# The filter's first product and softplus of groups 8 to 15, made in the second layer's edge loop

### Which function is being tuned?

```python
# second layer (L1): attention over edges
h = (x @ W.T).reshape(n, 8, 64)
e = leaky_relu(e_src + e_dst) * (1 + et_emb[edge_type]) * edge_weight[:, None]
alpha = softmax of e over the edges of one dst
out = zeros.at[dst].add(h[src] * alpha[:, :, None])          # loop over 64 tiles of 128 edges
out = layernorm(out + x) * ln_gamma + ln_beta

# third layer (L2): messages weighted by a filter
xs, xv = x[:, :C] @ W_in2f_s, x[:, C:] @ W_in2f_v            # then rows of idx_j
h = softplus(f_ij @ Wf1 + bf1) - log(2)                      # edges x 20 @ 20 x 128
W = (h @ Wf2 + bf2) * rcut_ij[:, None]                       # the filter, one row for each edge
m = products of sj, vj and the direction of r_ij, times columns of W
agg = segment_sum(m, idx_i)                                  # loop over 64 tiles of 128 edges
```

### What was edited?

- `filter_hidden` of groups 8 to 15 goes into the second layer's loop, once in eight tiles; none is left in the third layer's loop.
- `filter_soft` of these groups is cut into `filter_softplus`, `filter_shift` and `filter_high`, and ScalarE makes one of the three behind each of three tiles in a row of the second layer's loop. Its wait on `f_w_ps` stays for groups below 8 only.
- `filter_low` of these groups moves from GpSimd in the third layer to VectorE in the second layer's loop.
- The results lie in `HID` (groups 8 to 11, in the space of `LW`) and in `W2S` (groups 12 to 15) until `filter_tile` reads them in the third layer. The staging buffers `late` of the evicted filter tiles move from `W2S` to `HT`.
- The load of `L3_W1ab` (2048 KB) into `LW` moves from the start of the second layer's loop to tile 32 of the third layer's.
- `filter_tile` and `filter_evict` stay where they were.

```diff
-        LW = sb("LW", [P, 8, C])
+        LW_32 = under("LW_32", 8 * C, F32)
+        HID = sb("HID", [P, 4, 2, GE], F32R)
+        LW = LW_32[:].rearrange("p (k c) -> p k c", k=8)
...
-        late = [W2S_16[:].bitcast(F32)[:, k * C:(k + 1) * C] for k in range(4)]
+        late = [HT_16[:].bitcast(F32)[:, k * C:(k + 1) * C] for k in range(4)]
...
             if g < KP:
                 return [EN[:, g % 2, 2 * k:2 * k + 2].rearrange("p a b -> p (a b)") for k in range(2)]
-            return [HT[:, g % 2, k, 0] for k in range(2)]
+            if g < KP + 4:
+                return [HID[:, g - KP, k] for k in range(2)]
+            return [W2S[:, (g - KP - 4) // 2, (g - KP) % 2 * 2 + k] for k in range(2)]
...
         def loop_group(t):
-            g = KT + (t + 4) // 8
-            return g if t % 8 == 4 and g < NG else None
+            return KP + t // 8 if t % 8 == 4 else None
+        def soft_step(t):
+            return (KP + (t - 6) // 8, (t - 6) % 8) if t >= 6 and (t - 6) % 8 < 3 else None
+        def low_group(t):
+            return KP + t // 8 - 1 if t % 8 == 1 and t > 8 else None
...
         def hidden_bank(g):
-            return bank(7) if g < KT else bank(6)
+            return bank(7)
...
# sync engine
-            if layers > 3:
-                sp.wait_ge(sem("l1_mg_ps"), 1)
-                load(sp, LW[:], d["L3_W1ab"], "L3_W1ab")
...
-                rbf(KT)
-                rbf(KT + 1)
+                for g in range(KP + 2, NG):
+                    rbf(g)
...
                 for t in range(T):
                     if t >= 4:
                         filter_load(t)
-                    if t % 8 == 0 and KT + 2 + t // 8 < NG:
-                        rbf(KT + 2 + t // 8)
+                    if t == T // 2 and layers > 3:
+                        sp.wait_ge(sem("f_w_ps"), (KP + 4) * G)
+                        load(sp, LW, d["L3_W1ab"], "L3_W1ab")
...
# GpSimd, third layer
-                    if g == 0:
-                        for late_g in range(KP, KT):
-                            filter_low(late_g)
                     columns(g, g % 2, g >= 2)
-                    if g == 1:
-                        filter_low(KT)
-                    elif g % 2 == 0 and g and KT + g // 2 < NG:
-                        filter_low(KT + g // 2)
...
# ScalarE
-            def filter_soft(g):
-                hi, _ = filter_hid(g)
+            def filter_softplus(g):
                 act.wait_ge(sem("f_h_ps"), g + 1)
                 if g >= 2:
                     act.wait_ge(sem("f_lo"), g - 1)
                 act.activation(soft[g % 2], hidden_bank(g), ACT.Softplus, bias=bf1[:, 0:1]).then_inc(sem("f_y"), 1)
+            def filter_shift(g):
                 act.wait_ge(sem("f_y"), g + 1)
-                if g >= 2:
+                act.activation(soft[g % 2], soft[g % 2], ACT.Identity, bias=mlog2[:, 0:1]).then_inc(sem("f_ssp"), 1)
+            def filter_high(g):
+                hi, _ = filter_hid(g)
+                if 2 <= g < KP:
                     act.wait_ge(sem("f_w_ps"), (g - 1) * G)
-                act.activation(soft[g % 2], soft[g % 2], ACT.Identity, bias=mlog2[:, 0:1]).then_inc(sem("f_ssp"), 1)
                 act.wait_ge(sem("f_ssp"), g + 1)
                 act.activation(hi, soft[g % 2], ACT.Copy).then_inc(sem("f_hi"), 1)
...
# ScalarE, second layer's loop and behind it
-                        tile(g * G + j, j % 2, not (first and b == 0 and j < 2))
+                        t = g * G + j
+                        tile(t, j % 2, not (first and b == 0 and j < 2))
+                        if soft_step(t) is not None:
+                            (filter_softplus, filter_shift, filter_high)[soft_step(t)[1]](soft_step(t)[0])
...
-                for g in range(KP, KT):
-                    filter_soft(g)
+                filter_high(NG - 1)
                 act.preload_act_table_set("natural_log_exp_and_others")
                 norm("n1o")
...
# ScalarE, third layer's loop
-                        if loop_group(t) is not None:
-                            filter_soft(loop_group(t))
-                filter_soft(KT)
...
# TensorE, second layer's loop and behind it
+                        if loop_group(t) is not None:
+                            filter_hidden(loop_group(t))
...
-                for g in range(KP, KT):
-                    filter_hidden(g)
...
# TensorE, third layer's loop
-                        if loop_group(t) is not None:
-                            filter_hidden(loop_group(t))
...
-                filter_hidden(KT)
...
# VectorE, second layer's loop and behind it
+                        if low_group(t) is not None:
+                            filter_low(low_group(t))
...
                 low(T - 1, 1)
+                filter_low(NG - 1)
```

More of the change, by code:

```diff
@@ L175, in gnn_stack @@
         EN16 = HT_16[:].rearrange("p (t n) -> p t n", t=T)
-        DT16 = [MSG_16, flat(LW).bitcast(BF16)]
+        DT16 = [MSG_16, LW_32[:].bitcast(BF16)]
         ST16 = ST_16[:].rearrange("p (s h e) -> p s h e", s=2, h=NH)
@@ L437, in _ @@
                 sp.wait_ge(sem("l3_tab_ps"), 2)
-                load(sp, LW[:], d["L3_W3"], "L3_W3")
+                load(sp, LW, d["L3_W3"], "L3_W3")
             sp.wait_ge(sem("x_done"), layers)
@@ L464, in onehot_T @@
                 return last
[L467 to L471, removed]
             if layers > 1:
@@ L570, in filter_soft @@
                 act.activation(soft[g % 2], hidden_bank(g), ACT.Softplus, bias=bf1[:, 0:1]).then_inc(sem("f_y"), 1)
+            def filter_shift(g):
                 act.wait_ge(sem("f_y"), g + 1)
-                if g >= 2:
+                act.activation(soft[g % 2], soft[g % 2], ACT.Identity, bias=mlog2[:, 0:1]).then_inc(sem("f_ssp"), 1)
+            def filter_high(g):
+                hi, _ = filter_hid(g)
+                if 2 <= g < KP:
                     act.wait_ge(sem("f_w_ps"), (g - 1) * G)
-                act.activation(soft[g % 2], soft[g % 2], ACT.Identity, bias=mlog2[:, 0:1]).then_inc(sem("f_ssp"), 1)
                 act.wait_ge(sem("f_ssp"), g + 1)
                 act.activation(hi, soft[g % 2], ACT.Copy).then_inc(sem("f_hi"), 1)
+            def filter_soft(g):
+                filter_softplus(g)
+                filter_shift(g)
+                filter_high(g)
             def filter_evict(t):
@@ L836, in filter_hidden @@
                     pe.wait_ge(sem("f_y"), g)
-                if g > KT:
-                    pe.wait_ge(sem("f_ev"), loop_tile(8 * (g - KT) - 5) + 1)
                 pe.matmul(hidden_bank(g), Wf1[:], fT[:, g % 2], start=True, stop=True).then_inc(sem("f_h_ps"), 1)
@@ L848, in filter_tile @@
                     pe.wait_ge(sem("f_ev"), t)
-                    pe.wait_ge(sem("f_y"), min(NG, KT + 1 + (2 * (t - KT * G) + 5) // 8))
                 elif t >= 2:
```

### What does the profiler show before the change?

The page is one execution under the profiler, slowest core; times in us unless marked ns, Lnnn a source line. Parts: engine busy times, 40 slices in busy tenths (PEclk is TensorE's granted clock), DMA queues, the critical chain, the costliest instruction groups (busy, mean ns, idle before and its releaser), DMA issues.

```text
span 1008.2 us, 13631 instructions
## 1 busy us (share of the span) xinstructions
PE 927.0 (92%) x5060; PEld 721.4 (72%) x5060; DVE 662.4 (66%) x1432; ACT 447.4 (44%) x793; POOL 195.9 (19%) x149
## 2 busy tenths in 40 slices
PE   5798998999987899999998599999999999999995
PEld 3566776888865677777765458888888888888862
DVE  8788765577775798888998645455554455544424
ACT  6434233444444767776765223333433333333321
POOL 1000002344425456755662000000000000000000
PEclk9969798899997999999999799999999999999998
DMA  7112123100002333333322200000000000030000
GB/s 272 42 52 88 56 88 126 74 1 1 0 5 84 98 106 116 117 105 114 116 84 74 73 21 12 21 11 11 11 11 11 11 11 11 11 136 1 1 1 21
DMA packets 26599, 55.57 MB, mean 55 GB/s; under 512 B 4302, under 2 KB 4834, under 8 KB 25382
## 3 DMA queue, kind: packets, MB, share of 16 engines
q1 hardware_dynamic: 26534, 54.71, 16.5%
HBM read 37.38 MB, written 17.32 MB: 54 GB/s over the span
## 4 chain that ended last, share of the span: by engine, by line
PE 43%; DVE 10%; ACT 1%; issue 0%; DVEq 0%
PE PS L1105 12%; PE PS L1122 6%; PE PS L1121 6%; PE PS L1120 6%; PE PS L772 3%; PE PS L773 3%; DVE MSG L1576 3%; PE PS L766 2%; PE PS L1108 1%; PE PS L1107 1%; DVE U L1568 1%; DVE U L1563 1%; DVE U L1572 1%; DVE U L1565 1%; PE PS L1185 1%; PE PS L1174 1%
## 5 line engine op out<-in xcount | busy, mean ns | idle before, releaser
L772 PE MATMUL PS<-MSG,EN 128*128 128x512 f32 x512 | 205.0, 400 | 14.9 <-DVE MSG L1576 14.3
L773 PE MATMUL PS<-MSG,EN 128*128 128x512 f32 x512 | 200.5, 392 | 0.0
L772 PEld LDWEIGHTS PS<-MSG,EN 128*128 128x128 f32 x512 | 96.4, 188 | 50.1 <-DVE MSG L1576 29.3
L773 PEld LDWEIGHTS PS<-MSG,EN 128*128 128x128 f32 x512 | 96.6, 189 | 19.3 <-issue 0.2
L727 ACT ACTIVATE MSG<-U 128x512 fp32r<-128x512 f32 x64 | 40.5, 632 | 156.1 <-DVE U L1679 156.1
L1674 DVE TENSOR_TENSOR HT<-U,HT 128x512 fp32r<-128x512 f32 x64 | 44.3, 692 | 97.7 <-ACT U L730 97.7
L1120 PE MATMUL PS<-W2S,HT 128*128 128x512 f32 x256 | 99.6, 389 | 0.0
L1121 PE MATMUL PS<-W2S,HT 128*128 128x512 f32 x256 | 99.6, 389 | 0.0
L1122 PE MATMUL PS<-W2S,HT 128*128 128x512 f32 x256 | 99.6, 389 | 0.0
L1674 DVE TENSOR_TENSOR MSG<-U,MSG 128x512 fp32r<-128x512 f32 x64 | 44.3, 693 | 82.5 <-ACT U L730 82.5
L462 POOL TENSOR_SCALAR ST<-src_row,node_col 128x512 fp32r<-128x512 uint8 x32 | 49.8, 1569 | 229.3 <-PE PS L925 164.3
(11 more groups left out here) (292 smaller groups left out, 1837.7 us busy)
## 6 DMA issues: line engine op xcount, KB each, us to landing
WN<-l_filter_w SPq DMA_DIRECT2D x64, 256.0 KB, 2.6
l_filter_w<-WN SPq DMA_DIRECT2D x32, 256.0 KB, 2.0
l_filter_w<-W2S SPq DMA_DIRECT2D x32, 256.0 KB, 2.0
L<-in_ea64T SPq DMA_DIRECT2D x32, 128.0 KB, 2.7
LW<-in_L_W1ab SPq DMA_DIRECT2D x1, 2048.0 KB, 7.7
WN<-in_L_W SPq DMA_DIRECT2D x2, 1024.0 KB, 5.4
LW<-in_L_W SPq DMA_DIRECT2D x1, 2048.0 KB, 9.9
WN<-in_L_WT SPq DMA_DIRECT2D x1, 1024.0 KB, 7.3
```

The lines of the kernel that those rows point to most:

```text
L772: pe.matmul(o, lhsT, hi, start=start, stop=False, skip_group_check=skip)
L773: return pe.matmul(o, lhsT, lo, start=False, stop=stop, skip_group_check=skip)
```

### How long did it take before?

| | us |
|---|---|
| median of 3 runs | 1010.72 |
| lowest and highest | 1010.17, 1012.48 |
| the profiled execution's own time | 1010.28 |
| its span | 1008.2 |

### What did the forecast say?

The prediction took VectorE to set the third layer's loop's pace and TensorE to bound the second's. Its terms, -15.2 + 9.0 + 1.0 - 1.8 + 0.7 = -6.3 us, led to 1004.4 us, between 999.5 and 1009.5.

### Did it help?

New time over old: 0.9909, so faster.

The changed kernel takes 1001.33 us (median of 4 runs, 999.35 to 1001.81) against 1010.44 us before (median of 4 runs, 1009.77 to 1012.48). The ratio is 0.9909, with a 95% interval of 0.9887 to 0.9931: faster by 9.1 us. The profiled execution took 1001.25 us, its span is 999.5 us.

A forecast was written before the change was run, and what follows sets the result against it.

The forecast's parts named there:

- Third layer's loop, said to give 15.2 us: Third layer's loop: VectorE's waits for ScalarE's softplus passes all go, 13.0 us for five groups plus 2.24 us, 15.2 us saved.
- five tiles with a softplus at 2.6 us each: Third layer's loop: a tile with a softplus takes 5.83 us, one without 3.24 us; five groups give 13.0 us.
- the sixth, at the loop's start: Start of the third layer's loop: VectorE idles 2.24 us on ScalarE for the sixth group, and this goes.
- The product in a loop bound by TensorE, said to cost 1.1 us: Second layer's loop, TensorE busy 20.00 of 20 us: each product is paid in full at 1.1 us, eight make +9.0 us.
- the late scatters: Second layer's loop: scatters that come late, as VectorE has little free time per tile, add an estimated 1 us.
- The norm behind the loop, said to give 1.8 us: Norm behind the second layer's loop: most of its 2.40 us wait for ScalarE goes, -1.8 us.
- VectorE's last low part: Behind the second layer's loop: VectorE's last low part gives back 0.7 us of the gain.
- The way to be slower: Second layer's pipeline breaks, TensorE idle 1.5 us more per group; third loop recovers only 8 us: about 1014 us; slower: 0.09.

### Why was the prediction right, and which of its terms were not?

The prediction said 1004.4 us, between 999.5 and 1009.5; measured are 1001.33 us. Direction and range held, and so did the path: VectorE waits for ScalarE in the third layer's loop, and TensorE pays for the products in the second layer's. The size fell short by 3 us, and one step of the mechanism was incomplete: the prediction laid VectorE's wait to ScalarE's three passes alone and said nothing of ScalarE's own wait ahead of them.

**The main cause.** In the third layer's loop of the kernel before, ScalarE's program put the three softplus passes of a group between the high part of one tile and the next tile's work, at a place where TensorE had not yet made the product that they read. ScalarE stood idle for it 18.8 us over six groups (2.96 us for one in full swing), then worked 2.1 us on the passes, and VectorE, which sets that loop's pace, stood idle 15.1 us for ScalarE. It was the wait that made the passes costly: in the same loop, made in a row one tile later, they leave no such idle time behind the loop's start. After the change VectorE's idle time for ScalarE there is 0.2 us, and the loop fell from 221.7 to 205.1 us, by 16.6 us. That was partly paid for: the second layer's loop grew from 118.1 to 128.2 us, by 10.1 us. The stage between the loops gave 3.3 us.

**What was not needed.** With the products left in the third layer's loop and the same row of three passes made one tile later (and GpSimd's low part set between two of its one-hots), the kernel took 1000.58 us, ratio to before 0.9901 (0.9876 to 0.9926), as good as the whole change at 0.9909 (0.9887 to 0.9931). In the profiled executions it took 361.4 us from the second layer's first message to the third layer's last, the whole change 361.3 us and the kernel before 371.1 us: its third loop is 6.8 us longer than the change's, and its second loop does not pay for the products. With the passes cut in three steps and left there as well it took 1003.72 us, ratio 0.9928 (0.9901 to 0.9955), and 360.2 us for the same stretch. With the passes moved to the second layer but not cut in steps it took 1001.25 us, ratio 0.9910. So the gain can be had by ScalarE no longer standing before a product not yet made, and neither the removal of TensorE's work from the third layer's loop nor the cutting is needed for it. Whether the place of GpSimd's low part alone gives something in the kernel before was not tried; in the trace of that kernel no wait of the loop is put down to GpSimd.

**Third layer's loop, said to give 15.2 us: 16.6 us.** The prediction took five tiles with a softplus at 2.6 us each and 2.2 us for the sixth, at the loop's start. Four of the five held (5.83 or 5.84 us against 3.23 us for a plain tile; 10.3 us in all against the same tiles after the change), and so did the start (2.1 us). What failed is the first of the five, that of the filter's group 11: its step was 7.40 us, 4.0 us over the 3.42 us of the same tile after the change. TensorE had come behind there in the kernel before: it was busy without a gap from 333 to 344 us, and from 333.3 to 336.6 us of it the granted clock was 0.50 (the level of 1.2 GHz). That this made the product late is likely and was not tried apart; late it was: ScalarE's softplus began 1.66 us behind VectorE's first instruction of the tile (347.38 and 345.72 us), in full swing 0.30 us behind (433.85 and 433.55 us).

**The product in a loop bound by TensorE, said to cost 1.1 us and the late scatters 1 us in all: 1.27 us each, and no late scatter.** The step from matmul to matmul was read rightly (285.16 to 286.53 us is 1.37 us, 1.14 us over the plain 0.23 us), but the matmul behind the product takes 0.11 us longer too (0.34 us to the next one's start), so that VectorE's step grows from 1.81 to 3.08 us. The estimate of 1 us for scatters that come late was wrong: tiles with the new passes of ScalarE and VectorE step at 1.81 to 1.82 us. With the product cut to 32 of 512 columns and all passes whole, the surplus of its tile fell from 1.27 to 0.58 us. That 10.0 us were said and 10.1 us measured is luck: the two misses cancel.

**The norm behind the loop, said to give 1.8 us and to take 0.7 us for VectorE's last low part: 2.0 and 0.6 us.** The wait for ScalarE fell from 2.40 to 0.50 us.

**What was not in the sum: 1.9 us from GpSimd.** Before, GpSimd made two low parts and then its one-hots from 303.95 to 315.6 us, beside VectorE's norm passes (from 305.37 us on). After, it had no low parts to make, began its one-hots before the loop had ended, and was through at 313.8 us, before these passes began at 315.3 us. The same passes of VectorE took 1.42 and 1.42 us instead of 1.64 and 1.98 us. From the end of VectorE's wait for ScalarE to the start of its last norm pass it was 11.0 us before and 9.1 us after. With GpSimd held back until the passes began, and nothing else changed, they took 1.83 and 1.76 us, that stretch 11.2 us, and the stage between the loops 2.2 us more than after the change. The Trainium skill, GPSIMD Engine Reference, section "Key points", says that GpSimd shares its SBUF interfaces with VectorE and contends with instructions in a two-port mode or with two SBUF inputs. The trace of this run agrees: the `tensor_tensor` on two SBUF tensors took 1.61 instead of 1.22 us, while the statistics pass, with one input, stayed at 1.27 us (1.28 without GpSimd). A `tensor_scalar` of two elements for each partition took 0.54 instead of 0.17 us; in which mode it ran the trace does not show.

**The way to be slower** that the prediction named, a second layer's pipeline broken by the passes at 1.5 us a group, did not come about: in program order VectorE's low part asks for ScalarE's high part only behind the next tile's message, and even a row of three passes (2.1 us, in tiles of 1.81 us) is made up for within two tiles. The 1014 us named for it do not add up either: 1.5 us for each of eight groups on top of the products' 9.0 us, with 8 us recovered and 1.1 us from the norm, give about 1023 us; 1014 us come out only where the 12 us stand in place of the 9.0 us.

### What carries over to other kernels?

ScalarE works in program order, and an instruction that it came to before its input existed held up all the work behind it. Look in the waits for such a wait with a producer in the same loop, and try the consumer one iteration later before moving work to another stage: here that alone, with one GpSimd instruction set elsewhere, brought as much as the whole move. The products moved into a loop bound by TensorE were paid in full there (1.27 us each), while the passes moved to engines with slack were free, in steps or in a row. And ask what GpSimd does beside VectorE at each place: held back to stand beside the norm, its one-hots made VectorE's passes longer, and the stage between the loops 2.2 us, with nobody waiting for them.

### What did the runs show of the hardware?

- A `tensor_tensor` of GpSimd on two SBUF tensors (1.28 us) held a `tensor_tensor` of VectorE on two SBUF tensors up from 0.29 to 1.03 us. With the rows of passes one tile later this was the 0.75 us that each group still cost in the third layer's loop (3.98 and 3.23 us).
- A float32 product of 20 rows and 32 columns costs 0.58 us in a full TensorE queue, one of 512 columns 1.27 us. If the price grows evenly with the columns, some 0.5 us of it do not depend on them, an estimate from these two. Both appear as two matmuls in the trace.
- Code that no edit touched differed between profiled executions: from the third layer's last message to the end 461.0 to 465.0 us. The longest had two stretches of 3.2 to 3.3 us at a granted clock of 0.50 with TensorE busy throughout (582.5 to 585.8 and 971.7 to 974.9 us), where the kernel before had 1.00 from 592 to 1000 us and the changed one from 580 to 993 us. A gain of 2 or 3 us has to be read from a stage's own steps, not from the totals.
